# One-core decoder layer: batch 6's attention norm ahead of scan 12 of the last turn, its feed-forward between batch 7's attention, batch 5's ranks earlier

## What was changed

No operation is added, removed or resized, apart from batch 6's feed-forward (second matrix) of query half 0, whose eight-step sum is cut into pieces of 3, 2, 1 and 2 steps in program order. The rest is the order in which each engine issues its work.

- In the last turn, batch 6's attention norm (`ln1(L6)` on VectorE, root and affine on GpSimd, `normalise` on ScalarE) goes ahead of scan 12, where it came after it; the transposition `x2aT6` and the first two quarters of `ffn1_6` go from the tail into the turn.
- In the tail, the third and fourth quarters of `ffn1_6` go ahead of the last out-projection pieces; `ffn2_6` of half 0 is put between the steps of batch 7's attention, and that of half 1 right behind it, ahead of `x2aT7`; the shared expert's second product of batch 5 goes behind that.
- Batch 5's ranks and addresses (`crowded_rank`, `crowded_address`) go ahead of batch 7's transposition and softmax; on GpSimd `last_base_x1` goes ahead of `settle` of batch 4, and `last_x1_offset` between the scatters of batch 5.
- `last_shared(L6)` goes ahead of `crowded_rank(L6)` on TensorE, ahead of `ln23_last(L7)` on VectorE.

GpSimd:

```diff
+            def last_scans(s, p):
+                ln_root(L5, 2)
+                ln_root(L6, 1)
+                ln2_affine(L5, p)
+                ln1_affine(L6)
+                ln_root(L5, 3)
+                inflow(s, p, 14)
+                inflow(s, p, 15)
+                for c in range(4, NSOON):
+                    scatter(NB - 4, 0, c)
+                x1_offset(L6, 1 - p)
...
+                if s == L7:
+                    last_scans(s, p)
+                    return
...
+                last_base_x1()
                 settle(NB - 4)
-                last_base_x1()
-                last_x1_offset()
                 for c in range(QT * TOPK):
                     last_scatter(L5, c)
-                    if c == 9:
+                    if c == 5:
+                        last_x1_offset()
+                    if c == 11:
                         last_base2()
```

TensorE, the end of the turn and the tail:

```diff
                     gated_turned(s, p, 0, QF)
+                    if s == L7:
+                        x2aT6()
                     skip_(s, p, 3)
                     sum_(s, 12)
+                if s == L7:
+                    ffn1_6(0)
...
                     sum_(s, 13)
+                if s == L7:
+                    ffn1_6(1)
...
             def tail():
                 sum_(L7, 14)
-                x2aT6()
+                ffn1_6(2)
                 out7(0)
                 sum_(L7, 15)
                 out7(1)
-                ffn1_6(0)
                 gated_turned(L7, 1, 1, DA1[0])
+                ffn1_6(3)
                 out7(2)
                 out7(3)
-                ffn1_6(1)
+                crowded_rank(L5)
+                ffn2_6(0, 0, 3)
+                x1T7(0)
+                x1T7(1)
                 last_shared(L5, fT)
-                x1T7(0)
-                crowded_rank(L5)
-                x1T7(1)
                 q7(0)
                 q7(1)
+                ffn2_6(0, 3, 5)
                 scores7(0)
                 scores7(1)
+                ffn2_6(0, 5, 6)
                 pT7(0)
-                ffn1_6(2)
+                ffn2_6(0, 6, 8)
                 pT7(1)
                 merge7(0)
                 merge7(1)
-                ffn1_6(3)
-                last_shared_out(L5)
-                ffn2_6(0)
+                ffn2_6(1, 0, 8)
                 x2aT7(0)
                 x2aT7(1)
-                ffn2_6(1)
-                for f in range(4):
-                    ffn1_7(f)
+                last_shared_out(L5)
+                ffn1_7(0)
+                ffn1_7(1)
+                ffn1_7(2)
                 x2T6()
+                ffn1_7(3)
                 last_router(L6, 0)
                 last_router(L6, 1)
+                last_shared(L6, fT)
                 crowded_rank(L6)
-                last_shared(L6, fT)
```

VectorE:

```diff
+                if s == L7:
+                    ln1(L6)
                 if exists(s):
                     scan(s, 12)
...
-                if exists(s - 1):
+                if exists(s - 1) and s < L7:
                     ln1(s - 1)
...
                 router(L5)
-                choose_last(L5, key)
+                choose(L5, key)
                 y(L7, 1, 3)
+                masked(L5)
                 weigh(L5, rows_of[L5], key)
                 ln0_last()
+                crowded_address(L5)
                 last_shared(L5)
                 softmax_last(0)
                 softmax_last(1)
-                crowded_address(L5)
                 ln1_last()
                 ln23_last(L6, (0, 1))
...
                 crowded_address(L6)
+                last_shared(L6)
                 ln23_last(L7, (0,))
-                last_shared(L6)
```

More of the change, by code:

```diff
@@ L947, in turn @@
                     normalise(s - 2, 2, x2[p], pair(QF))
+                if s == L7:
+                    normalise(L6, 1, x2a, x2a)
                 if exists(s + 2) and s > -1:
@@ L955, in turn @@
                     decay(s, p, 14)
+                if s == L7:
+                    x2aT6_out()
                 if exists(s - 2):
@@ L974, in turn @@
                 if s == L7:
-                    x2aT6_out()
+                    ffn1_6(0)
+                    ffn1_6(1)
             def last_eps():
@@ L1056, in tail @@
                 chosen_exp(L5)
+                ffn1_6(2)
                 gated_out(L7, 1, 1, DA1[0])
                 last_eps()
-                ffn1_6(0)
+                ffn1_6(3)
                 root0(0)
                 root0(1)
+                x1T7_out(0)
+                x1T7_out(1)
                 last_shared(L5)
-                x1T7_out(0)
-                ffn1_6(1)
-                x1T7_out(1)
                 q7_out(0)
@@ L1083, in tail @@
                 root3(L6, 1)
+                x2T6_out()
                 ffn1_7(2)
-                x2T6_out()
                 ffn1_7(3)
                 chosen_exp(L6)
+                last_shared(L6)
                 root2(L7, 0)
                 root3(L7, 0)
-                last_shared(L6)
                 root2(L7, 1)
@@ L1629, in ffn1_6, with ffn2_6 @@
                 ins.then_inc(h_f.sem, 1)
-            def ffn2_6(q):
+            def ffn2_6(q, k0, k1):
                 pe.wait_ge(h_c.sem, h_c.at(L6, 4))
-                for k in range(KF):
+                for k in range(k0, k1):
                     ins = mm(two(PB)[:, q, :], hT[:, k, rows_half(q)], w_2[:, k, :], start=k == 0, stop=k == KF - 1)
-                if q == QT - 1:
+                if q == QT - 1 and k1 == KF:
                     ins.then_inc(ff_f.sem, 1)
@@ L1833, in choose, with masked @@
                     v.match_replace(rep[:, q, :], top[:, q, :], lg[:, q, :], TAKEN).then_inc(pick.sem, 1)
+            def masked(b):
+                dve.wait_ge(pick.sem, pick.at(b, 4))
+                v.tensor_scalar(msk_b[:, :, :], rep[:, :, :], PICKED, None, ALU.is_ge).then_inc(mask_d.sem, 1)
             def choose_last(b, lg):
                 choose(b, lg)
-                dve.wait_ge(pick.sem, pick.at(b, 4))
-                v.tensor_scalar(msk_b[:, :, :], rep[:, :, :], PICKED, None, ALU.is_ge).then_inc(mask_d.sem, 1)
+                masked(b)
             def weigh(b, rows_, lg):
```

## What the kernel has to compute

```python
x = layernorm(x + mamba(x))                      # scan over 256 steps, 512 channels x 16 states
# cross attention with ctx
Q = x @ Wq + bq ; K = ctx @ Wk + bk ; V = ctx @ Wv + bv
merged = softmax(Q @ K.T * scale) @ V @ Wo + bo
h0 = layer_norm(x + 2 * ctx + merged, ln1_g, ln1_b)       # "attention norm"
h  = relu(h0 @ W1 + b1) @ W2 + b2                          # feed-forward
x = layernorm(x + layer_norm(h0 + h, ln2_g, ln2_b))
# experts
probs = sigmoid(x @ router_w.T + expert_bias)
top_w, top_idx = top_k(probs, 8) ; top_w = 2.5 * top_w / (sum(top_w) + 1e-9)
routed = sum over the 8 experts of top_w * (silu(x @ w_gate[e].T) @ w_down[e].T)
shared = silu(x @ w_gate_shared.T) @ w_down_shared.T
out = layernorm(x + routed + shared)
```

## Baseline

| | before |
|---|---|
| time, median of 3 (lowest to highest) | 1081.67 us (1078.8 to 1085.27) |
| the profiled execution, time / span | 1086.31 / 1084.6 us |
| granted TensorE clock, mean | 0.942 |
| TensorE busy | 890.3 us (82%) |
| VectorE busy | 818.1 us (75%) |
| ScalarE busy | 632.0 us (58%) |
| GpSimd busy | 746.6 us (69%) |

### Profiler output for the unedited kernel

How to read it: one execution, slowest core, us unless ns; L and a number is a source line. 1 busy time by engine, 2 the same in 40 slices (tenths; PEclk the granted TensorE clock), 3 DMA queues, 4 the chain that set the end, 5 groups by cost and what they waited for, 6 DMA issues and landing times. The chain is left out here.

```text
span 1084.6 us, 17808 instructions
## 1 busy us (share of the span) xinstructions
PE 890.3 (82%) x5032; PEld 740.6 (68%) x5032; DVE 818.1 (75%) x1595; ACT 632.0 (58%) x1578; POOL 746.6 (69%) x649
## 2 busy tenths in 40 slices
PE   6778878998998989989949888609998989989475
PEld 4566666786776877867847767508887878778354
DVE  0689899899999999999999956735655555555176
ACT  4786685876976966957846544205555555455100
POOL 1554667757879989889899976555777777777400
PEclk9888899999999999999989899958999999999698
DMA  7492834924134143151061112449998989997495
GB/s 246 175 301 104 267 106 156 345 77 128 47 104 139 49 140 102 54 190 70 22 204 54 52 54 93 150 154 325 321 295 268 295 261 300 285 298 239 186 344 208
DMA packets 118060, 195.48 MB, mean 180 GB/s; under 512 B 17476, under 2 KB 82914, under 8 KB 115522
## 3 DMA queue, kind: packets, MB, share of 16 engines
q1 hardware_dynamic: 79410, 134.28, 38.4%
q0 software_dynamic: 16592, 35.46, 9.0%
q10 hardware_dynamic: 21952, 24.51, 7.1%
HBM read 155.21 MB, written 75.64 MB: 213 GB/s over the span
## 5 line engine op out<-in xcount | busy, mean ns | idle before, releaser
L467 POOL TENSOR_TENSOR inf_all<-bc_all,du 128x1024 f32<-128x1024 f32 x128 | 300.2, 2362 | 58.5 <-DVEq L1746 44.4
L1748 DVE TENSOR_TENSOR_SCAN DA<-DA,inf_all 128x1024 f32<-128x1024 f32 x128 | 293.2, 2291 | 16.7 <-ACT DA L737 10.8
L2294 POOL DMA_INDIRECT yp_dram<-u,sz x216 | 212.8, 985 | 77.5 <-issue 45.8
L737 ACT ACTIVATE DA<-dl,a_neg 128x255 f32<-128x255 f32 x512 | 212.0, 462 | 0.2
L2361 ACT ACTIVATE u<-DA,sz 128x256 f32<-128x256 f32 x216 | 102.4, 474 | 116.7 <-DMA yp_dram<-u,sz 84.5
L1755 DVE TENSOR_TENSOR hb_all<-DA,bc_all 128x1024 f32<-128x1024 f32 x128 | 156.0, 1218 | 8.3 <-DVE DA L1748 0.5
L2329 PE MATMUL DA<-hb_all,sz 128*128 128x256 f32 x432 | 136.8, 399 | 19.9 <-ACT sz L2354 19.5
L2322 PE MATMUL DA<-sz,hb_all 128*128 128x128 f32 x864 | 133.9, 278 | 3.0 <-issue 3.0
L1172 PE MATMUL Y<-ident,hb_all 128*128 128x128 f32 x1024 | 134.0, 281 | 0.8 <-DVE hb_all L1755 0.8
L1172 PEld LDWEIGHTS Y<-ident,hb_all 128*128 128x128 f32 x1024 | 122.6, 146 | 8.6 <-issue 2.1
L2322 PEld LDWEIGHTS DA<-sz,hb_all 128*128 128x128 f32 x864 | 115.4, 195 | 3.4 <-issue 3.4
(11 more groups left out here) (491 smaller groups left out, 1679.4 us busy)
## 6 DMA issues: line engine op xcount, KB each, us to landing
hb_all<-in_w_moe SPq DMA_DIRECT2D x216, 256.0 KB
bc_all<-bc_dram SPq DMA_DIRECT2D x32, 1024.0 KB, 5.8
inf_all<-xe_dram SPq DMA_DIRECT2D x216, 140.0 KB
bc_all<-yp_dram SPq DMA_DIRECT2D x16, 1024.0 KB, 7.1
xe_dram<-zeros ACTq DMA_DIRECT2D x2, 7420.0 KB, 25.8
xe_dram<-zeros ACTq DMA_DIRECT2D x1, 7560.0 KB, 27.1
yp_dram<-u,sz POOLq DMA_INDIRECT x216
w<-in_w SPq DMA_DIRECT2D x2, 1024.0 KB, 7.0
```

The source lines that it names most:

```text
L467: g.tensor_tensor(inf[(b * NTAU + t) % NI][:, :, :], bc[gr][:, 0, :, :], du[p][:, c, :].unsqueeze(1).to_broadcast([P, SG, T]), ALU.mult).t ...
L737: ins = s.activation(da[:, n, 1:T], dl[p][:, c, 1:T], ACT.Exp, scale=a_neg[:, c, st:st + 1])
L1748: v.tensor_tensor_scan(da[:, :], da[:, :], inf[(b * NTAU + t) % NI][:, :, :].rearrange("p n t -> p (n t)"), 0.0, ALU.mult, ALU.add).then_i ...
L2294: g.indirect_dma_start(yp_dram, bass.IndirectOffsetOnAxis(ap=pid[:, half * UNROLL + s_:half * UNROLL + s_ + 1], axis=0), ys[s_][:, :], Non ...
```

## On the chip

The edit saved 0.96% of the run time.

The changed kernel takes 1072.34 us (median of 5, 1071.31 to 1073.78), the kernel before in the same comparison 1082.88 us (median of 5, 1078.80 to 1085.27). The ratio is 0.9904, with a 95% interval of 0.989 to 0.9917: 10.5 us faster.

What follows compares the result with a forecast made beforehand. The prediction took GpSimd's scatters, held by addresses, to set the end where the change acts. Batch 6's first scatter moving from 684.24 to 674 gave about 10 us, less nothing behind it: 1071.5 us, range 1066 to 1078.

Steps and rivals of the forecast that it cites:

- The mechanism that it named: Tail: feed-forward fills TensorE's waits, so batch 6's second norm, addresses and first scatter come earlier, about 10 us in sum.
- GpSimd must be free by then: GpSimd's tail: batch 5's scatters start about 647 and end near 670, before batch 6's first at about 674.
- the landing of batch 4's scatters: GpSimd's tail: batch 5's scatters can start once batch 4's have landed; last goes out at 643.19, so about 647.
- The attention 3 us earlier: Batch 7's attention in the tail: about 3 us earlier than 649.37, since the ranks no longer split it.
- The norm at 655 us: Batch 6's second norm on VectorE: moves from 665.73 to about 655, 10.7 us, with half 1 ending near 654.5.
- Behind the norm: Batch 6's addresses follow its norm, less about 0.5 us for the fourth ffn1_7 quarter put ahead of the router.
- 674 us for the first scatter: GpSimd's tail: batch 6's first scatter goes out at about 674 instead of 684.24, about 10 us.
- Batch 7's chain the same length: Tail behind batch 6: batch 7's chain keeps its length and shifts too, no size given.
- The risk named: Before inflow 14: inserted norm and 2.6 us affine stall last scans some 5 us, tail slips, 1088 us; slower 0.04.

## Afterwards

### Why the prediction was right, point by point

The prediction gave 1071.5 us and a range of 1066 to 1078; measured were 1072.34 us. The mechanism that it named is the one that the runs show; that the sum came out within 1 us is in part luck, as the points below say.

**The main cause.** The experts start when GpSimd has issued the last scatter; the last sixteen follow the sixteen of batch 6, and those waited for addresses that hang on batch 6's second norm. That norm waited 7.04 us on VectorE for the feed-forward, which TensorE computed behind batch 7's attention. With the feed-forward in TensorE's waits the norm starts at 653.85 us instead of 665.73, batch 6's first scatter goes out at 673.90 instead of 684.24, and the last of all at 716.99 instead of 726.91. This was shown from three sides, each by one move undone or made alone: with half 0 of the second matrix put back in one piece behind the merges the kernel took 1077.48 us; with the norm put back behind scan 12, so that the first two quarters of the feed-forward's first matrix lay in the tail again, 1079.47 us; and with batch 5's ranks alone moved forward, but norm and feed-forward left, 1083.14 us against 1082.04 us for the kernel before, that is, nothing.

**GpSimd must be free by then: right, and it needed the ranks.** The prediction had batch 5's scatters from 647 to 670 us; they ran from 646.61 to 669.3. It took the landing of batch 4's scatters for what releases them. In the trace the wait of 1.61 us is ended by the addresses on VectorE, written at about 645.8. The landing is an estimate of 645.4: GpSimd's last scatter of batch 4 ended at 643.70, and in the kernel before it waited 1.71 us for the landing behind the same one. So the two limits lie close together and the one named was not the one that bound; without the 1.46 us by which an add of GpSimd stretched VectorE's address work here (last section) it would have been. With the feed-forward moved but mask, ranks and addresses back in their old place the kernel took 1076.63 us. The two parts are not additive: the ranks are worth 0 us alone and some 3 us at the last scatter with the feed-forward in its new place (4.8 us by the ratios 0.9948 and 0.9904, whose intervals reach 1.5 to 1.8 us to each side). The trace with them put back shows why: VectorE, busy with 4.3 us of address work and what follows it, comes to the norm at 657.46 without a wait, while TensorE had the sum ready at 656.0. In the kernel before VectorE had that time to spare, for it waited 7.04 us for the sum.

**The attention 3 us earlier: right in size by luck, mostly wrong in cause.** The softmax began at 646.04 instead of 649.37 us, 3.33 us, and the prediction put all of it down to the ranks no longer splitting the attention. Of these, 1.70 us were there at the end of the scans already: 0.57 us before anything that was changed, 1.13 us because VectorE no longer waits 0.89 us for GpSimd's affine and its wait for inflow 14 is shorter. Counted from the last product, the softmax moved from 18.4 to 16.8 us; with mask, ranks and addresses put back it stood at 18.1 us. So they account for 1.3 us, and 1.1 us of these are there before the attention begins: in the run with them put back the mask, ahead of VectorE's product with the last sum, took 1.69 us beside GpSimd's instructions instead of 0.46. For the split attention itself some 0.2 us are left.

**The norm at 655 us: measured 653.85.** Better by 1.1 us than the prediction, for half 1 of the sum ended at 653.8 and not at 654.5. The prediction gave TensorE's clock no part in this, and it has one: in the profiled execution before it fell to 0.50 as the tail began, and the same few matmuls took 1.5 us longer there than with the ranks alone moved, where it stayed at 1.00. So up to about 1.5 us of the 11.88 are not the wait for the feed-forward (last section).

**Behind the norm: mis-sized.** The prediction took off 0.5 us for the fourth quarter of batch 7's feed-forward, put ahead of batch 6's router. From the start of the norm to the pick of the experts the time grew from 10.15 us (665.73 to 675.88) to 11.60 us (653.85 to 665.45), 1.45 us, in three parts:

- The root: VectorE waited 1.73 us for ScalarE, 0.42 us before. ScalarE's program has the copy of batch 7's first feed-forward quarter ahead of the root, and TensorE now starts that quarter 1.1 us behind the norm's start (654.95), where it started it 0.2 us ahead of it before (665.53). Cost 1.3 us.
- The fourth quarter of batch 7's feed-forward stands between batch 6's transposition and its router: 3.12 us from transposition to pick before (672.76 to 675.88), 4.16 us after (661.29 to 665.45). Cost 1.0 us, where 0.5 us was predicted.
- Against this stands a collision that ended, worth 0.84 us.

ScalarE's timeline of the kernel after shows the root (L1015) behind the copy:

```profile
656.93 0.84 ACT L1069 ACTIVATE hT<-DA,b 128x256 f32<-128x256 f32 x2 [2.21 <-PE DA L1605]
657.66 0.47 ACT L1015 ACTIVATE sz<-sz 128x1 f32<-128x1 f32 x2
```

The two errors, 1.1 us to the good and 0.95 us to the bad, cancel, so that 674 us for the first scatter came out as 673.90 us is luck.

**Batch 7's chain the same length: right.** From batch 6's addresses to batch 7's it took 20.2 us before (ad_i written at 683.26, batch 7's at 703.50) and 20.8 us after (672.92 and 693.71), though the shared expert of batch 6 no longer stands between the two halves of batch 7's norm. Before, VectorE waited 1.08 us there for it. What was gained was lost to TensorE's clock: it stayed at 1.00 through this chain in the profiled execution before and fell to 0.50 in the one after. With the ranks alone moved, the chain had the old order and the low clock, and took 22.0 us; against that the new order is 1.2 us shorter. GpSimd now waits 0.69 us instead of 0.31 for these addresses: the two are level (without these addresses to wait for, the next scatter could have gone 0.4 us sooner), and the next gain in the tail needs both batches' chains shorter.

**The risk named did not come.** The norm and the affine ahead of scan 12 were to stall the last scans by up to 5 us. VectorE's wait for inflow 14 fell from 0.85 to 0.37 us, and the scans ended earlier.

### What to carry to other kernels

Look for the product that the last wait on the critical chain names, and ask which waits of its engine lie ahead of it: cutting an accumulation into pieces that fit between the steps of a dependent chain cost the chain 0.3 us here and was worth over 3 us. An engine's queue that comes free earlier is worth nothing until what feeds it is earlier too (0 us here); what feeds it was worth 5 to 6 us by itself and some 3 to 5 us more with both, so such moves must be tried together and not only one by one. After a move, count each chain from a common event ahead of the change; two executions may differ by a us or two before the first changed instruction.

### What the runs showed of the hardware beyond this

**VectorE and GpSimd block each other.** The pair of VectorE instructions that adds batch 6's residual (each with two inputs of 128x256 in SBUF and a column of scales) took 0.90 us alone, and 1.74 or 2.57 us when GpSimd's add of 1.27 to 1.29 us fell on it. VectorE's timeline before, and the add on GpSimd's:

```profile
668.83 1.74 DVE L2084 SCALAR_TENSOR_TENSOR x2e<-x2e,sz,x 128x256 f32<-128x256 f32 x2
```

```profile
668.59 1.29 POOL L638 TENSOR_TENSOR dl<-dl,rows 128x512 f32<-128x512 f32 x1
```

After:

```profile
658.25 0.90 DVE L2116 SCALAR_TENSOR_TENSOR x2e<-x2e,sz,x 128x256 f32<-128x256 f32 x2
```

In the changed kernel it hits another one: the first small add of the bf16 mask sums took 1.69 us (at 643.41, with GpSimd's add at 643.72), where it takes 0.23 us otherwise. The Trainium skill, page "SBUF — State Buffer", section "Who interferes with whom", says that a VectorE instruction with two SBUF inputs contends with a GpSimd instruction that reads SBUF, over a pair of ports that is an exclusive lock. The stretched times agree that the two contend. In each pair only one instruction was stretched: to 1.34 us in the kernel before, and with the norm put back the second one from 0.48 to 2.17 us. That loss of 1.7 us is more than the add's own 1.27 us. By the records this instruction and the small add began 0.60 and 0.31 us ahead of GpSimd's and ended 0.30 and 0.10 us behind its end, so they look as if held up to there; how that comes about stays open.

**TensorE's clock falls to the lower level in the pauses of batch 7's chain.** In busy time by windows of the kernel after, the clock column is the one behind POOL (1.00 is 2.4 GHz, 0.50 is 1.2 GHz):

```profile
676.00:681.00 5.00, 1.90 (x10) 1.04 (x8) 3.96 (x15) 1.15 (x4) 3.78 (x5) 0.99 0.28 109
681.00:684.00 3.00, 2.41 (x6) 1.77 (x7) 0.57 (x1) 1.67 (x2) 2.35 (x3) 0.50 0.56 194
684.00:690.00 6.00, 4.80 (x25) 4.20 (x25) 3.70 (x21) 0.49 (x2) 4.51 (x5) 0.50 0.32 121
```

TensorE was busy for 1.90 of the 5 us ahead of the fall. The four matmuls of the shared expert in the low stretch took 2.04 us against 1.10 us in the profiled execution before, where the clock stayed at 1.00 from 686 to 700 us, and the router's 1.27 against 0.71 us. All four experiments show 2.05 us for the shared expert at that place, also the one with the kernel before's order of it, so this is not a mark of the change alone. The whole chain from batch 6's addresses to batch 7's took 20.2 us at the high level before and 22.0 us with the same order at the low one, 1.7 us more; in the four kernels with the new order it took 20.8 us.

**And it can fall as the tail begins.** Busy time by windows from 630 to 640 us: of the kernel before, of the one with the ranks alone moved, of the one with the norm put back, and of the kernel after:

```profile
630.00:640.00 10.00, 8.57 (x39) 7.37 (x40) 5.93 (x23) 2.90 (x8) 8.44 (x9) 0.83 0.20 75
630.00:640.00 10.00, 7.79 (x45) 6.46 (x46) 7.50 (x24) 2.54 (x7) 8.70 (x8) 1.00 0.16 61
630.00:640.00 10.00, 10.00 (x55) 8.81 (x54) 5.28 (x25) 4.25 (x10) 8.00 (x9) 0.88 0.24 88
630.00:640.00 10.00, 10.00 (x65) 8.97 (x64) 7.87 (x33) 4.43 (x11) 8.49 (x9) 1.00 0.19 73
```

TensorE's timeline before, at the low level (L1532 is the out-projection, L1172 the last sum), and after (L1557 and L1191):

```profile
631.64 1.92 PE L1532 MATMUL DA<-w_out,u 128*128 128x256 f32 x4
633.35 1.46 PE L1172 MATMUL Y<-ident,hb_all 128*128 128x128 f32 x8
```

```profile
630.65 1.03 PE L1557 MATMUL DA<-w_out,u 128*128 128x256 f32 x4
631.51 1.04 PE L1191 MATMUL Y<-ident,hb_all 128*128 128x128 f32 x8
```

From the start of batch 6's transposition to the start of the second piece of the out-projection TensorE took 3.90 us in the kernel before (630.74 to 634.64) and with the norm put back, and 2.40 us with the ranks alone moved (632.62 to 635.02): 1.5 us. All three have the old order here and wait 1.3 us for GpSimd ahead of the transposition; in the 6 us from 625 to 631 TensorE was busy for 2.7 us in the kernel before. In the three kernels with the norm ahead of scan 12 it was busy for all 6 of them, and the clock stayed at 1.00. So filling the end of the turn may keep the clock up as well; with one profiled execution of each kernel that is not shown. At the last scatter this gain of up to 1.5 us and the loss of up to 1.7 us in batch 7's chain go against each other.
